# A fused Flamingo layer: the fourth pass's larger mask goes ahead of the residual addition on VectorE

## The chip, the cores and the metric

The kernel runs on one core of one Trainium2 chip. The metric is the device time of one execution in microseconds (us), the median over the runs. Engines are called as in the profile: PE is TensorE's matmul row, PEld its weight loads, DVE VectorE, ACT ScalarE, POOL GpSimd, SP SyncE; DVEq is the sequencer of VectorE, on which register instructions run.

## The reference

The layer is gated cross attention followed by a gated mixture of experts. Attention weights come from sparsemax (a projection on the simplex: scores minus a threshold tau, clipped at zero) in place of softmax.

```
x = x + tanh(g_xattn) * xattn(layernorm(x), ctx, ctx)      # 2 x 1024 tokens, D = 256, 16 heads, 77 context rows
    attn = sparsemax(q k^T / sqrt(16));  out = (attn v) Wo + bo
x = x + tanh(g_ffn) * ffn(layernorm(x))                    # 8 experts, top 1, capacity 384 rows, exact gelu
```

## The kernel before, in words

Setup (to about 75 us) projects the context and the queries and guesses each threshold. The attention stage (about 75 to 285 us) is the one that the change touches. The expert stage follows, with its own queues and tiles.

**The attention stage.** The tokens stand in two streams, one for each batch element, s = 0 and 1, of eight chunks with 128 tokens each. For a chunk, the scores of all heads stand in PSUM as ten tiles of 128 columns: key rows on the partitions, tokens along the columns. The threshold is found by Newton steps: four passes (`PASSES = 4`) per chunk. Each pass k does this:

- ScalarE writes `r = relu(S)` as 16-bit numbers (`relu(i, s, k, n)`, L627).
- VectorE writes the mask `msk = r > 0` (`mask(i, s, k, n)`, L895), from pass 2 on.
- TensorE adds up r and msk over the rows of each head, into the X bank of the stream (`summed`, L1316 to L1330; its matmuls stand under L1170, the helper that issues them).
- VectorE takes the Newton step (`newton`, L909 to L931) and writes it to `partsT`.
- TensorE adds the step to the scores (`move`, L1332 to L1337).

Each of these works on two pieces, `PIECES = ((0, 4), (4, NT))` with NT = 10. So piece n = 0 has 512 columns and piece n = 1 has 768; piece 1 is the larger one. After the fourth pass the outputs are formed (`weighted`, `completed`), corrected on VectorE (`corrected`), turned by TensorE (`turn_out`, L1368) and copied by ScalarE (`turned_out`, L631). TensorE projects them (`project`, L1374), and VectorE adds the residual (`added`, L951 to L956: `x1 = tg * X + x`, shown in the profile as x<-X,tg,x).

**What sets the order.** There is no scheduler. Each engine's block calls `half(f, i, l, j)` from `halves_of_chunks` (L430), and the order of calls in it is the order of its queue. A half starts chunk i of stream f, takes chunk j of the other stream l through passes 3 and 4, and finishes the outputs of stream f's chunk before (prev). One trip of the loop has two halves: the first has f = 0 and l = 1, called kind A here; the second has f = 1 and l = 0, kind B. A last half without a new chunk (i is None) follows with f = 0 and l = 1. The engines meet by semaphores alone: a `wait_ge` ahead of an instruction holds it and what stands behind it in the queue. In the loop the values waited for, and the addresses of the chunk, come from registers, which cost instructions of their own.

Around the change the queues are these, in one half:

- ScalarE: turned_out(prev, f), relu(j, l, 4, 1), relu(i, f, 1, 0), relu(j, l, 4, 0).
- TensorE: move(j, l, 3, 1), two score tiles and guessed(i, f, 0), project(prev, f), move(j, l, 3, 0), summed(i, f, 1, 1 and 0), summed(j, l, 4, 1 and 0), move(i, f, 1, ...), move(j, l, 4, 0).
- VectorE: newton(j, l, 3), added(prev, f), mask(j, l, 4, 1), mask(j, l, 4, 0), newton(i, f, 1), newton(j, l, 4).

Two waits matter most. `added` waits for the projection (`fast.y`), and `summed(i, f, 1, 1)` waits for `added` (`fast.x1`, L1317), since it writes the X bank that `added` reads:

```
                if k == 1 and n == 1:
                    pe.wait_ge(fast.x1[s], i + 1)
                if k > 1:
                    pe.wait_ge(fast.mask[s], fast.masked(i, k, n))
```

Of the kernel before, what the change touches and what calls it, by code (L numbers as in the profile page):

```python
# [118 lines left out]
def flamingo_layer(nc, x_d, ctx_d, gx_d, gf_d, wq_d, bq_d, wk_d, bk_d, wv_d, bv_d, wo_d, bo_d,  # L119
                   rw_d, w1_d, b1_d, w2_d, b2_d, cst_d, sel_d, neg_d, out_d):  # L120
    with ExitStack() as ctx:
# [601 lines left out]
        def _(dve):  # L723
# [98 lines left out]
            def products(j):  # L822
                dve.wait_ge(s_qh, j + 1)
                for g in range(DH):
                    dve.wait_ge(s_cq, j * DH + g + 1)
                    nc.vector.tensor_tensor(qcq[:, g, j * 512:(j + 1) * 512], spread_bank[g],
                                            qh[:, g, j * 512:(j + 1) * 512], ALU.mult).then_inc(s_qq, 1)

            def guess(j):
                dve.wait_ge(s_sdT, j + 1)  # L830
                nc.vector.tensor_scalar(tau0[0:2 * Q, j * 512:(j + 1) * 512], sdT, GUESS[0], GUESS[1], ALU.mult, ALU.add)
                nc.vector.tensor_scalar(slope[j // 2][:, j % 2 * 512:(j % 2 + 1) * 512], sdT, SLOPE[0], SLOPE[1],
                                        ALU.mult, ALU.add).then_inc(s_t0, 1)
# [43 lines left out]
            def logits_of_input():  # L877

                dve.wait_ge(s_lr, 1)
                nc.vector.tensor_copy(woe[:, :, D:XW], router_wo).then_inc(s_rt, 1)  # L880
                nc.vector.tensor_tensor(oh[:], wide(mv[:, :, 0]), row(router_sum), ALU.mult).then_inc(s_rt, 1)
                dve.wait_ge(s_rt, 2)
                nc.vector.tensor_tensor(t3[:], t3[:], oh[:], ALU.add).then_inc(s_rt, 1)
                dve.wait_ge(s_rt, 3)
                nc.vector.scalar_tensor_tensor(xe[:, :, D:XW], row(router_bo), tg[:, 0:1], t3[:], ALU.mult, ALU.add).then_inc(s_rt, 1)
                dve.wait_ge(s_rt, 4)
# [3 lines left out]
            def mask(i, s, k, n):  # L890


                cols = slice(PIECES[n][0] * P, PIECES[n][1] * P)
                dve.wait_ge(fast.relu[s], fast.ready(i + 1, k, n))
                nc.vector.tensor_scalar(mh[:, s, cols], rh[:, s, cols], 0.0, FLOOR if k <= PASSES else 0.0, ALU.is_gt, ALU.max).then_inc(fast.mask[s], 1)  # L895
# [7 lines left out]
            def left_out(i, s):  # L903
                mask(i, s, PASSES + 1, 0)
                low(i, s, 0)
                low(i, s, 1)
                mask(i, s, PASSES + 1, 1)

            def newton(i, s, k):  # L909


                link = links[s]
                link.at(fast.links * i + max(k - 2, 0))
                dve.wait_ge(fast.sum[s], PASSES * i + k)
                lower, upper = slice(0, 2 * Q), slice(2 * Q, 4 * Q)

                def inverted(part):
                    return nc.vector.tensor_scalar(inverse[part, s, :].bitcast(I32), count[s].bitcast(I32), -1.0, float(ONE_OVER), ALU.mult, ALU.add)  # L918

                if k == 1:  # L920
                    by = slope[s][:, bass.ds(i * P, P)]
                else:
                    by = inverse[lower, s, :]
                    link(inverted(lower))
                if k < PASSES:
                    nc.vector.scalar_tensor_tensor(partsT[lower, s, :], total[s], -1.0, by, ALU.add, ALU.mult).then_inc(fast.step[s], 1)
                else:
                    link(inverted(upper))
                    nc.vector.scalar_tensor_tensor(way[lower, s, :], total[s], -1.0, by, ALU.add, ALU.mult)
                    link(nc.vector.scalar_tensor_tensor(scaled[lower, s, :], count[s], -1.0, inverse[upper, s, :], ALU.mult, ALU.mult))  # L930
                    nc.vector.scalar_tensor_tensor(partsT[lower, s, :], scaled[lower, s, :], 2.0, way[lower, s, :], ALU.add, ALU.mult).then_inc(fast.step[s], 1)  # L931

            def corrected(i, s):

                out, moved = (ap.rearrange("p (h e) -> p h e", e=HW) for ap in (X[s][:, OUT_AT:OUT_AT + OW], S[s][:, 0:OW]))
                link = links[s]
                link.at(fast.links * i + PASSES + 1)
                dve.wait_ge(fast.fsum[s], i + 1)
                link(nc.vector.tensor_scalar(cnt[:, s, :].unsqueeze(2), moved[:, :, HD:HW], 1.0, None, ALU.max))
                link(nc.vector.reciprocal(cnt[:, s, :], cnt[:, s, :]))  # L940
                dve.wait_ge(fast.offs[s], i + 1)
                nc.vector.scalar_tensor_tensor(delta[:, s, :].unsqueeze(2), out[:, :, HD:HW], -1.0, cnt[:, s, :].unsqueeze(2),  # L942
                                               ALU.add, ALU.mult).then_inc(fast.delta[s], 1)
                dve.wait_ge(fast.delta[s], i + 1)
                nc.vector.tensor_tensor(shift[:, s].rearrange("p (h d) -> p h d", d=HD), moved[:, :, 0:HD],
                                        delta[:, s, :].unsqueeze(2).to_broadcast([P, H, HD]), ALU.mult).then_inc(fast.mv[s], 1)
                dve.wait_ge(fast.mv[s], i + 2)
                nc.vector.tensor_tensor(exact[:, s].rearrange("p (h d) -> p h d", d=HD), out[:, :, 0:HD],
                                        shift[:, s].rearrange("p (h d) -> p h d", d=HD), ALU.subtract).then_inc(fast.fix[s], 1)

            def added(i, s):  # L951
                c = i + CB * s
                dve.wait_ge(fast.y[s], i + 1)
                dve.wait_ge(s_xb, i + CB * s + 1)
                nc.vector.scalar_tensor_tensor(x1e[:, bass.ds(c, 1), :], X[s][:, OUT_AT:OUT_AT + XW].unsqueeze(1), tg[:, 0:1],  # L955
                                               xe[:, bass.ds(c, 1), :], ALU.mult, ALU.add).then_inc(fast.x1[s], 1)  # L956

            def measured(i, s):
                c = i + CB * s
                dve.wait_ge(fast.x1[s], i + 2)  # L960
                nc.vector.bn_stats(stats[:, bass.ds(c, 1), :].squeeze(1), x1[:, bass.ds(c, 1), :].squeeze(1)).then_inc(s_st, 1)

            def half(f, i, l, j):
                first = i == 0 if isinstance(i, int) else False
                prev = CB - 1 if i is None else i - 1
                if not first:
                    left_out(prev, f)
                if j is not None:
                    mask(j, l, 3, 1)
                    mask(j, l, 3, 0)  # L970
                if not first:
                    corrected(prev, f)
                if j is not None:
                    newton(j, l, 3)
                if not first:
                    added(prev, f)
                if j is not None:
                    mask(j, l, 4, 1)
                    mask(j, l, 4, 0)
                if first and f == 0:  # L980
                    products(3)
                if i is not None:
                    newton(i, f, 1)
                if first and f == 0:
                    guess(3)
                    logits_of_input()
                if j is not None:
                    newton(j, l, 4)
                if i is not None:
                    mask(i, f, 2, 1)  # L990
                    mask(i, f, 2, 0)
                if not first:
                    measured(prev, f)
                if i is not None:
                    newton(i, f, 2)

            dve.wait_ge(s_zero, 64)
            halves_of_chunks(dve, half)
            left_out(CB - 1, 1)
            corrected(CB - 1, 1)  # L1000
# [596 lines left out]
```

## Time and profile before

| what | us |
|---|---|
| median of three runs | 490.3 |
| lowest and highest of the three | 486.44, 490.43 |
| the profiled execution, its own time | 490.4 |
| its span, first to last instruction | 488.6 |

The own time is 1.8 us more than the span, which lies around the instructions. Starts in the rows are counted from the start of the span. A time in a row of the timeline is followed by the length, the engine, the line, what it writes and reads, how many, and in square brackets the idle time of the engine ahead of it with what ended it.

### The profile page before, as it was taken

To read this page: it belongs to the slowest core of one execution; us is meant where nothing else is said; L and a number is where in the kernel's file an instruction comes from. 1 tells how busy PE (TensorE), PEld (TensorE's weight loads), DVE (VectorE), ACT (ScalarE), POOL (GpSimd) and SP (SyncE) were. 2 spreads that over 40 slices of the span, in tenths; PEclk is the share of its full clock that TensorE was granted. 3 is DMA by queue.
4 is the path that set the end of the run, shared out by engine and by line. 5 is a ranking of instruction groups with operands and counts; after the bars stand their busy time and mean duration, and the time that the engine had idled before them with its cause. 6 is when DMAs were issued, how large, how long until landed. Compare 5 with 4: busy or idle time off the path is not lost.

```text
span 488.6 us, 11386 instructions
## 1 busy us (share of the span) xinstructions
PE 368.5 (75%) x4326; PEld 291.9 (60%) x4326; DVE 296.2 (61%) x825; ACT 246.4 (50%) x449; POOL 76.4 (16%) x135
## 2 busy tenths in 40 slices
PE   2979987888888888888887620049999999999920
PEld 2779875767766666666665410027767767767610
DVE  6764534666777777777676544126676677667315
ACT  1224634555555555555555229017777677777500
POOL 5075500000000000000000005700211220220220
PEclk9957988899899999999999655559999999999975
DMA  8994000000000000000000001243436536610029
GB/s 254 346 378 180 1 1 1 3 3 0 0 0 0 0 0 0 0 0 0 0 0 1 0 4 61 106 153 131 135 122 240 182 84 231 230 62 0 34 68 307
DMA packets 25810, 40.53 MB, mean 83 GB/s; under 512 B 1877, under 2 KB 21694, under 8 KB 25275
## 3 DMA queue, kind: packets, MB, share of 16 engines
q1 hardware_dynamic: 22992, 34.14, 20.8%
q0 software_dynamic: 1920, 5.31, 2.9%
q10 hardware_dynamic: 875, 0.78, 0.6%
q8 instruction: 14, 0.23, 0.2%
q14 instruction: 9, 0.07, 0.0%
HBM read 27.47 MB, written 12.75 MB: 82 GB/s over the span
## 4 chain that ended last, share of the span: by engine, by line
PE 50%; DVE 27%; issue 13%; ACT 4%; DMA 3%; DVEq 1%; ACTq 1%; POOLq 0%; POOL 0%; SPq 0%
PE S L1170 15%; PE S L1534 8%; PE S L1546 8%; PE X L1170 7%; DVE rlo L901 4%; PE X L1374 4%; PE S L1237 3%; DVE hT L918 3%; DVE qT L1124 2%; ACT hT L709 2%; DVE eo L1137 2%; DVE x L955 2%; DMA qT<-token_rows 1%; DMA b1r<-b_dram 1%; PE X L1228 1%
## 5 line engine op out<-in xcount | busy, mean ns | idle before, releaser
L627 ACT ACTIVATE r<-S 128x768 f16<-128x768 f32 (+1 forms) x160 | 107.3, 702 | 95.7 <-PE S L1170 95.7
L1546 PE MATMUL S<-r,qT 128*128 128x256 f16 x384 | 73.8, 274 | 7.3 <-DVE qT L1124 7.3
L1170 PE MATMUL S<-partsT,nega 128*128 128x128 bf16 x640 | 56.2, 229 | 18.1 <-DVE partsT L931 14.7
L707 ACT ACTIVATE qT<-S,b1e 128x384 f16<-128x384 f32 x64 | 37.1, 580 | 63.6 <-PE S L1534 63.6
L1124 DVE TENSOR_TENSOR qT<-hT,qT 128x384 f16<-128x384 f32 x64 | 35.6, 557 | 50.1 <-ACT hT L709 50.1
L1170 PEld LDWEIGHTS S<-partsT,nega 128*128 128x128 bf16 x640 | 41.1, 102 | 30.9 <-DVE partsT L931 17.5
L1546 PE MATMUL S<-w2l,qT 128*128 128x256 f16 x192 | 52.5, 273 | 0.0
L1546 PEld LDWEIGHTS S<-r,qT 128*128 128x128 f16 x384 | 37.6, 98 | 21.7 <-DVE qT L1124 11.9
L1170 PE MATMUL S<-qT,KB 128*128 (+1 forms) x320 | 48.5, 294 | 1.7 <-DVE of_rows L875 1.7
L557 POOL DMA_INDIRECT token_rows<-eo,place x24 | 24.7, 1030 | 129.8 <-DVE eo L1137 124.9
L1534 PE MATMUL S<-xh,KB 128*128 128x384 f16 x128 | 42.5, 332 | 2.1 <-issue 2.1
L1170 PEld LDWEIGHTS S<-qT,KB 128*128 128x128 f32 x320 | 41.6, 201 | 1.7 <-issue 1.7
L1534 PE MATMUL S<-xh,VB 128*128 128x384 f16 x128 | 42.5, 332 | 0.0
L1534 PE MATMUL S<-xl,KB 128*128 128x384 f16 x128 | 42.5, 332 | 0.0
L895 DVE TENSOR_SCALAR msk<-r 128x512 f16<-128x512 f16 (+1 forms) x128 | 37.3, 318 | 7.5 <-ACT r L627 5.0
L1170 PE MATMUL X<-r,indq 128*32 128x128 f16 x640 | 31.2, 224 | 12.8 <-DVE x L955 9.0
L709 ACT ACTIVATE hT<-S,b1e 128x384 f32<-128x384 f32 x64 | 36.6, 572 | 0.0
L541 POOL TENSOR_TENSOR rest<-delta 128x16 f32<-128x16 f32 x16 | 3.4, 215 | 209.6 <-DVE delta L942 209.6
L955 DVE SCALAR_TENSOR_TENSOR x<-X,tg,x 128x264 f32 (+1 forms) x16 | 7.9, 493 | 44.4 <-PE X L1374 44.4
L1170 PEld LDWEIGHTS X<-r,indq 128*32 128x32 f16 x640 | 19.6, 96 | 22.7 <-issue 16.2
L1523 PE MATMUL X<-cst,bufr 128*128 128x128 f32 x48 | 7.2, 292 | 27.6 <-issue 27.6
L1170 PE MATMUL X<-msk,indq 128*32 128x128 f16 x480 | 26.1, 226 | 0.0
(195 smaller groups left out, 692.6 us busy)
## 6 DMA issues: line engine op xcount, KB each, us to landing
w<-w_dram SPq DMA_DIRECT2D x16, 1024.0 KB, 10.2
dispatch_rows<-x SPq DMA_DIRECT2D x2, 1584.0 KB, 15.7
bufr<-dispatch_rows SPq DMA_DIRECT2D x8, 396.0 KB, 5.3
x<-x_dram SPq DMA_DIRECT2D x4, 512.0 KB, 10.9
token_rows<-x SPq DMA_DIRECT2D x2, 1024.0 KB, 10.7
qT<-token_rows SPq DMA_DIRECT2D x4, 512.0 KB, 6.1
out_dram<-x SPq DMA_DIRECT2D x4, 512.0 KB, 4.1
b2b<-b_dram SPq DMA_DIRECT2D x8, 128.0 KB, 4.6
```

The source lines that it names most:

```text
L557: gp.indirect_dma_start(out=y_d, out_offset=bass.IndirectOffsetOnAxis(ap=place[:, e % 2, t:t + 1], axis=0), in_=eo[:, e % 2, t, :], in_off ...
L627: nc.scalar.activation(rh[:, s, a * P:b * P], S[s][:, a * P:b * P], ACT.Relu).then_inc(fast.relu[s], 1)
L707: nc.scalar.activation(hh[:, f, :], bank, ACT.Gelu, bias=b1e[:, s, f:f + 1], scale=1 / WS)
L709: nc.scalar.activation(hT[:, f % 2, :], bank, ACT.Gelu, bias=b1e[:, s, f:f + 1], scale=1 / WS).then_inc(s_ge, 1)
L895: nc.vector.tensor_scalar(mh[:, s, cols], rh[:, s, cols], 0.0, FLOOR if k <= PASSES else 0.0, ALU.is_gt, ALU.max).then_inc(fast.mask[s], 1)
L901: nc.vector.scalar_tensor_tensor(rlo[:, s, cols], S[s][:, cols], 0.0, rh[:, s, cols], ALU.max, ALU.subtract).then_inc(fast.low[s], 1)
L955: nc.vector.scalar_tensor_tensor(x1e[:, bass.ds(c, 1), :], X[s][:, OUT_AT:OUT_AT + XW].unsqueeze(1), tg[:, 0:1], xe[:, bass.ds(c, 1), :], ...
L1124: nc.vector.tensor_tensor(hl[:, f, :], hT[:, f % 2, :], hh[:, f, :], ALU.subtract).then_inc(s_hl, 1)
L1170: return mm(out, lhsT, rhs, start=first, stop=True, skip_group_check=True)
L1374: last = mm(X[s][:, OUT_AT:OUT_AT + XW], oT[:, s, g, :], woe[:, g, :], start=g == 0, stop=g == DH - 1)
L1534: last = mm(S[0][:, (f % 2) * 512:(f % 2) * 512 + CAP], w1_part(w, s, k, f), r[:, s, k, :], start=n == 0, stop=n == len(products) - 1)
L1546: last = mm(S[1][:, 512 * t:512 * t + D], h[:, f, t * P:(t + 1) * P], w2_part(w, s, f), start=f == 0 and n == 0, stop=f == FT - 1 and n == 2)
```

## The change

The call of mask(j, l, 4, 1), the mask over the 768 columns of piece 1 in the fourth pass, moves ahead of added(prev, f) in VectorE's queue. Mask (4, 0) stays behind it. No instruction is added or taken away, no wait changes its value, and the queues of the other engines are as before.

```diff
                 if j is not None:
                     newton(j, l, 3)
+                if j is not None:
+                    mask(j, l, 4, 1)
                 if not first:
                     added(prev, f)
                 if j is not None:
-                    mask(j, l, 4, 1)
                     mask(j, l, 4, 0)
```

The places where both calls stand in one half are 15: seven halves of kind A, seven of kind B, and the last half. The queue of VectorE in a half of kind A before; a_relu1 is the semaphore that ScalarE raises for stream 1, a_y0 the one that the projection raises for stream 0, a_sum0 and a_sum1 are those of TensorE's sums:

```order
 L926 SCALAR_TENSOR_TENSOR partsT<-X,hT 64x128 [waits a_link1]
 L955 ISA [waits s_xb,a_y0]
 L955 SCALAR_TENSOR_TENSOR x<-X,tg,x 128x264
 L894 REGISTER_ALU
 L895 TENSOR_SCALAR msk<-r 128x768 [waits a_relu1]
 L894 REGISTER_ALU
 L895 TENSOR_SCALAR msk<-r 128x512 [waits a_relu1]
 L914 ISA
 L926 ISA [waits a_sum0]
 L926 SCALAR_TENSOR_TENSOR partsT<-X,scale 64x128
```

And the same place with the change:

```order
 L926 SCALAR_TENSOR_TENSOR partsT<-X,hT 64x128 [waits a_link1]
 L894 REGISTER_ALU
 L895 TENSOR_SCALAR msk<-r 128x768 [waits a_relu1]
 L955 ISA [waits s_xb,a_y0]
 L955 SCALAR_TENSOR_TENSOR x<-X,tg,x 128x264
 L894 REGISTER_ALU
 L895 TENSOR_SCALAR msk<-r 128x512 [waits a_relu1]
 L914 ISA
 L926 ISA [waits a_sum0]
 L926 SCALAR_TENSOR_TENSOR partsT<-X,scale 64x128
```

The mask of 768 columns and the register instruction for its wait now stand between the step of the third pass (partsT) and the addition (x); the addition has only the mask of 512 columns right behind it.

On the same engine in a half of kind B, where stream 0 is the one in its fourth pass and the addition is stream 1's, the difference of the two queues is this:

```order
 L926 SCALAR_TENSOR_TENSOR partsT<-X,hT 64x128 [waits a_link0]
+L894 REGISTER_ALU
+L895 TENSOR_SCALAR msk<-r 128x768 [waits a_relu0]
 L954 REGISTER_ALU [waits a_y1]
 L955 ISA [waits s_xb]
 L955 SCALAR_TENSOR_TENSOR x<-X,tg,x 128x264
-L894 REGISTER_ALU
-L895 TENSOR_SCALAR msk<-r 128x768 [waits a_relu0]
 L894 REGISTER_ALU
```

The same two instructions move here; two register instructions, of which the first waits for the projection (a_y1), stay directly ahead of the addition.

## Rows read from the trace of the kernel before

**Rows 1.** The profile page's first part: busy us (share), instructions.
```profile
span 488.6 us, 11386 instructions
...
PE 368.5 (75%) x4326; PEld 291.9 (60%) x4326; DVE 296.2 (61%) x825; ACT 246.4 (50%) x449; POOL 76.4 (16%) x135
```

**Rows 2.** Costliest groups on the page: busy, mean ns | idle before, releaser.
```profile
L955 DVE SCALAR_TENSOR_TENSOR x<-X,tg,x 128x264 f32 (+1 forms) x16 | 7.9, 493 | 44.4 <-PE X L1374 44.4
```

**Rows 3.** Chain that ended last, half of kind A: start, us, what.
```profile
196.51 0.96 PE X L1374 x4
...
197.50 0.08 DVEq L955
...
197.64 0.50 DVE x L955
...
198.28 0.47 PE X L1170 x10
...
198.88 0.06 DVE partsT L926
...
199.23 0.27 DVE hT L918
```

**Rows 4.** Timeline of kind A, narrow windows; DVE, ACT, last matmuls of summed(4, 0).
```profile
194.67 0.28 DVE L926 SCALAR_TENSOR_TENSOR partsT<-X,hT 64x128 bf16<-64x128 f32 x1
195.82 0.81 ACT L627 ACTIVATE r<-S 128x768 f16<-128x768 f32 x1
...
197.64 0.49 DVE L955 SCALAR_TENSOR_TENSOR x<-X,tg,x 128x264 f32 x1 [2.68 <-PE X L1374]
197.72 0.60 ACT L627 ACTIVATE r<-S 128x512 f16<-128x512 f32 x1 [0.57 <-PE S L1170]
198.05 0.35 DVE L895 TENSOR_SCALAR msk<-r 128x768 f16<-128x768 f16 x1
198.35 0.30 DVE L895 TENSOR_SCALAR msk<-r 128x512 f16<-128x512 f16 x1
198.88 0.28 DVE L926 SCALAR_TENSOR_TENSOR partsT<-X,scale 64x128 bf16<-64x128 f32 x1 [0.24 <-PE X L1170]
198.90 0.22 PE L1170 MATMUL X<-msk,indq 128*32 128x128 f16 x2
199.19 0.62 DVE L918 TENSOR_SCALAR hT<-X 64x128 int32<-64x128 int32 x2
```

**Rows 5.** Timeline of kind B, narrow windows; the same instructions.
```profile
258.00 0.81 ACT L627 ACTIVATE r<-S 128x768 f16<-128x768 f32 x1
...
259.89 0.60 ACT L627 ACTIVATE r<-S 128x512 f16<-128x512 f32 x1 [0.57 <-PE S L1170]
259.90 0.49 DVE L955 SCALAR_TENSOR_TENSOR x<-X,tg,x 128x264 f32 x1 [2.77 <-PE X L1374]
260.31 0.35 DVE L895 TENSOR_SCALAR msk<-r 128x768 f16<-128x768 f16 x1
260.57 0.29 DVE L895 TENSOR_SCALAR msk<-r 128x512 f16<-128x512 f16 x1
261.10 0.22 PE L1170 MATMUL X<-msk,indq 128*32 128x128 f16 x2
261.14 0.28 DVE L926 SCALAR_TENSOR_TENSOR partsT<-X,r 64x128 bf16<-64x128 f32 x1 [0.28 <-PE X L1170]
261.45 0.62 DVE L918 TENSOR_SCALAR hT<-X 64x128 int32<-64x128 int32 x2
```

**Rows 6.** Timeline of the last half: ACT, DVE.
```profile
270.24 0.81 ACT L627 ACTIVATE r<-S 128x768 f16<-128x768 f32 x1 [0.40 <-PE S L1170]
...
272.11 0.49 DVE L955 SCALAR_TENSOR_TENSOR x<-X,tg,x 128x264 f32<-128x264 f32 x1 [2.78 <-PE X L1374]
...
273.06 0.29 DVE L895 TENSOR_SCALAR msk<-r 128x512 f16<-128x512 f16 x1 [0.19 <-ACT r L627]
```

**Rows 7.** Chain that ended last, in the last half.
```profile
272.43 0.61 ACT r L627
...
273.50 0.32 PE X L1170 x8
```

## The prediction, made before the changed kernel was timed

> **What bounds the kernel now.** I read the page first, then the chain of waits over one half, then the timeline of the same half engine by engine. On the page TensorE is the busiest engine with 368.5 us of a span of 488.6 [rows 1], but no engine is full, so the attention stage is bound by a chain that passes from engine to engine. The page's costliest groups show where VectorE stands in it: the addition (x) has 44.4 us of idle time ahead of it, in 16 places, so 44.4 / 16 = 2.8 us each, and all of it is ended by the projection on TensorE [rows 2]. That is the gap into which the change puts a mask.
>
> The chain of one half says what the end of that gap is worth [rows 3]. The projection ends at 196.51 + 0.96 = 197.47. A register instruction of VectorE that waits for it runs at 197.50, the addition at 197.64, the ten matmuls of summed(i, f, 1) at 198.28, the Newton step of pass 1 (partsT) at 198.88, and the step of pass 4 (hT) behind it. Neither mask of pass 4 is in this chain. Whatever makes the addition later makes the half later one for one; what frees VectorE behind the addition helps only if something in the chain waits for VectorE there.
>
> **What the moved mask costs where it lands.** It runs 0.35 us in either kind of half [rows 4, 5]. It needs relu(j, l, 4, 1), which in the half of kind A ends at 195.82 + 0.81 = 196.63 [rows 4]. From the end of a relu to the start of a mask that waited for it takes about 0.03 us: in the half of kind A the mask of 512 columns starts at 198.35, and its relu ended at 197.72 + 0.60 = 198.32 [rows 4]; in the last half 273.06 against 272.43 + 0.61 = 273.04 [rows 6, 7]. So the moved mask would run from 196.66 to 197.01. VectorE has nothing else there: partsT ended at 194.67 + 0.28 = 194.95 and the addition starts at 197.64 [rows 4]. The margin is 197.64 - 197.01 = 0.63 us. The register instruction that waits for the projection ran at 197.50 [rows 3]; behind the mask's own start at 196.66 it still has 0.84 us to get into place.
>
> In the half of kind B the relu ends at 258.00 + 0.81 = 258.81, the mask would run from 258.84 to 259.19, and the addition starts at 259.90: margin 0.71 us [rows 5]. In the last half the relu ends at 271.05, the mask at 271.43, and the addition starts at 272.11: margin 0.68 us [rows 6]. These margins are stable by structure, since the relu and the projection both follow from the same earlier step on TensorE, in a fixed order. So the insertion costs 0 in all 15 places. The cover is the wait for the projection; without it each half would lose up to the mask's 0.35 us.
>
> **What its removal behind the addition brings.** Three things could start earlier.
>
> - Mask (4, 0). In the half of kind A it starts 0.03 us behind its relu, so it is held by ScalarE already: gain 0 [rows 4]. In the half of kind B its relu ends at 259.89 + 0.60 = 260.49, so it could start at 260.52 in place of 260.57: 0.05 us earlier [rows 5]. In the last half it is held by its relu again [rows 6, 7]: gain 0.
> - The Newton step of pass 1. It had 0.24 us (kind A) and 0.28 us (kind B) of idle VectorE ahead of it and was released by TensorE [rows 4, 5]. The masks do not hold it: gain 0.
> - The sums of pass 4 and, behind them, the Newton step of pass 4 (hT, L918). The last matmuls of these sums end at 198.90 + 0.22 = 199.12 (kind A) and 261.10 + 0.22 = 261.32 (kind B). hT starts at 199.19 and 261.45, 0.07 and 0.13 us behind them, but in both cases 0.03 us behind the end of the step ahead of it on VectorE, 198.88 + 0.28 = 199.16 and 261.14 + 0.28 = 261.42 [rows 4, 5]. The constant distance speaks for VectorE as what holds it, not the sums.
>
> So the 0.05 us of the half of kind B most likely stop at hT. I bound this from both sides: no gain where VectorE holds hT, and 7 x 0.05 = 0.35 us where the sums do. I take 0, since the distance of 0.03 us is the nearer row.
>
> The Trainium skill gives a reason for that distance. Its page "VectorE: DVE Perf Modes", section "Two Vector instructions with no wait between them", says that a VectorE instruction whose input starts in another group of 32 partitions than the last read of that memory starts only when all earlier ones have finished. hT reads the counts, in the upper partitions of X, and the step ahead of it reads the totals in the lower ones, so it would be held. The trace agrees as far as it goes: hT follows the end by 0.03 us, while the mask of 768 columns starts 0.08 us ahead of the addition's end, 198.05 against 198.13 [rows 4]. By that rule the gain in the half of kind B is 0; without it, up to the 0.35 us above.
>
> The sum goes against the profiled execution's own time, 490.4 us (span 488.6 plus 1.8 around it): 490.4 + 15 x 0 - 0 = 490.4. This execution stands 0.1 us above the median of the three runs, so I predict 490.3.
>
> **The rivals.**
>
> Slower, by an addition that comes late. The mask now stands ahead of the addition and holds the queue while it waits for relu(j, l, 4, 1). If that relu, or register work behind the mask, ends too late, the addition moves, and with it summed(1), the Newton step and the half. It decides once the relu ends more than 0.63 us (kind A) or 0.71 us (kind B) later than now [rows 4, 5]. The price at full length is the mask's 0.35 us in each of the 14 halves in the loop, 4.9 us: 495.3 us. A weak form is one step like the register instruction's, 197.50 to 197.64 or 0.14 us [rows 3], coming to lie behind the projection's wait: 14 x 0.14 = 2.0, so 492.4. For it speaks only that the queue is in order; against it speak the margins.
>
> The Trainium skill backs its mechanism: "Perfetto Trace Analysis", section "Per-engine timelines", says that VectorE's queue is strictly first in, first out, so the addition cannot pass a waiting mask. The rows of before agree in order, and no row of before shows a mask waiting there.
>
> Faster, by VectorE being relieved. If the 0.35 us behind the addition were in the way of the Newton step, for example through the handing on of the addition's signal, the gain would be 14 x 0.35 = 4.9 us: 485.5 us. The idle 0.24 and 0.28 us ahead of that step, ended by TensorE [rows 4, 5], speak against it.
>
> A little faster, by the sums of pass 4. If hT does follow these sums, the half of kind B brings 0.35 us in all, and with an equal 0.05 us in the half of kind A 0.7 us: 489.7 us. This lies inside what a measurement leaves open.
>
> That the mask does not run earlier at all is excluded by the order of the queue; it can only be late.
>
> **How the numbers follow.** No change (490.0 to 490.4): 0.80. A little faster (489.7 or near): 0.09. The weak form of the late addition (to 492.4): 0.05. The relieved VectorE: 0.03. The late addition at full length: 0.03. The measurement of this kernel can tell about 1%, 4.9 us, from no change. The two large cases sit at that bound, and the rest stays inside it. A run of this kernel can also come out low by itself: the three runs of before reach from 486.44 to 490.43. I therefore give faster 0.04, same 0.93, slower 0.03. The range goes from the lowest run less the bound of the gain, 486.44 - 0.35 = 486.1, to the weak form of the late addition, 492.4.
>
> **What would show it.** In the changed kernel's timeline the mask of 768 columns starts about 1.7 us behind partsT (196.66 - 194.95), with ScalarE's relu as its releaser, and the idle time of VectorE directly ahead of the addition falls from 2.7 or 2.8 us to 0.63 (kind A), 0.71 (kind B) and 0.68 (last half). The distance from the projection's end to the addition stays 0.17 us in the half of kind A (197.47 to 197.64), and that from the addition to the Newton step of pass 1 stays 198.88 - 197.64 = 1.24 us. If the addition starts later against the projection, the slower rival holds; if the Newton steps of pass 1 or 4 come nearer to the addition, one of the faster ones does. I am wrong if the half of either kind changes its length by over 0.1 us.

## The result, and the profile after

| | kernel before | changed kernel |
|---|---|---|
| median of 22 runs each, us | 490.51 | 490.41 |
| lowest to highest, us | 485.05 to 493.17 | 481.51 to 493.12 |
| the profiled execution, its span, us | 490.4, 488.6 | 482.04, 480.2 |

The comparison gives a ratio of 0.9874, 95% interval 0.983 to 0.9918, while the medians differ by 0.02%. The ratio compares only runs within 1.5% of each kernel's own fastest one; that is 21 of the 22 runs of before (fastest 485.05) but 6 of the 22 of the changed kernel (fastest 481.51), so it sets one group of the changed kernel's runs against nearly all of before's.

Two things have to be explained: whether the moved mask does anything, and where the 8.4 us between the two profiled spans come from.

**The place of the change.** VectorE in a half of kind A of the changed kernel, from the timeline (start, us, line, operation, in brackets the idle time ahead and what ended it):

```profile
190.74 0.36 DVE L895 TENSOR_SCALAR msk<-r 128x768 f16<-128x768 f16 x1 [1.71 <-ACT r L627]
191.71 0.49 DVE L955 SCALAR_TENSOR_TENSOR x<-X,tg,x 128x264 f32 x1 [0.61 <-PE X L1375]
192.42 0.29 DVE L895 TENSOR_SCALAR msk<-r 128x512 f16<-128x512 f16 x1 [0.22 <-ACT r L627]
192.95 0.28 DVE L926 SCALAR_TENSOR_TENSOR partsT<-X,scale 64x128 bf16<-64x128 f32 x1 [0.24 <-PE X L1171]
193.27 0.62 DVE L918 TENSOR_SCALAR hT<-X 64x128 int32<-64x128 int32 x2
```

And in a half of kind B, the same view:

```profile
202.98 0.36 DVE L895 TENSOR_SCALAR msk<-r 128x768 f16<-128x768 f16 x1 [1.72 <-ACT r L627]
204.04 0.49 DVE L955 SCALAR_TENSOR_TENSOR x<-X,tg,x 128x264 f32 x1 [0.70 <-PE X L1375]
204.66 0.29 DVE L895 TENSOR_SCALAR msk<-r 128x512 f16<-128x512 f16 x1
205.28 0.28 DVE L926 SCALAR_TENSOR_TENSOR partsT<-X,r 64x128 bf16<-64x128 f32 x1 [0.33 <-PE X L1171]
205.60 0.62 DVE L918 TENSOR_SCALAR hT<-X 64x128 int32<-64x128 int32 x2
```

The mask starts 1.71 us behind partsT, and 0.61 and 0.70 us of idle time stay ahead of the addition, in place of 2.68 and 2.77 [rows 4, 5]. From the addition to the Newton step of pass 1 it is 192.95 - 191.71 = 1.24 us in kind A, as in [rows 4]; in kind B 1.24, as in [rows 5]. From the addition to hT it is 1.56 in both kinds, against 1.55. The distance from an addition to the next in the same stream, one trip of the loop, is 24.96 to 24.98 us in the undisturbed trips of both profiles; so are called here the trips behind the first one in which TensorE's granted clock stays at its upper level. So within the loop the change moved 0.35 us of VectorE's work and nothing else.

The groups of the addition and of the masks in the list of costliest groups (busy, mean ns, idle time ahead), to be set beside [rows 2]:

```profile
L955 DVE SCALAR_TENSOR_TENSOR x<-X,tg,x 128x264 f32 (+1 forms) x16 | 7.9, 492 | 12.6 <-PE X L1375 12.6
L895 DVE TENSOR_SCALAR msk<-r 128x512 f16<-128x512 f16 (+1 forms) x128 | 38.3, 319 | 35.0 <-ACT r L627 31.7 <-issue 1.3
```

and the group of the masks in the kernel before:

```profile
L895 DVE TENSOR_SCALAR msk<-r 128x512 f16<-128x512 f16 (+1 forms) x128 | 37.3, 318 | 7.5 <-ACT r L627 5.0
```

VectorE's idle time ahead of the additions fell from 44.4 to 12.6 us. Ahead of the masks it rose from 7.5 to 35.0, of which ScalarE's relu ends 31.7. The same wait now stands under another name.

**Where the 8.4 us lie.** Counting from addition to addition in the two profiles:

| stretch | before, us | after, us | difference |
|---|---|---|---|
| start to the first addition | 97.07 | 91.73 | 5.34 |
| first addition to the last one in the loop | 162.83 | 162.24 | 0.59 |
| to the addition of the last half | 12.21 | 11.15 | 1.06 |
| to the sixteenth addition, behind the halves | 12.22 | 12.00 | 0.22 |
| from there to the end of the span | 204.2 | 203.1 | 1.1 |

The largest part, 5.34 us, lies ahead of the first addition, and the first moved mask starts at 90.75 in the changed kernel. What runs before it is the same program in both. In the setup the first products of the queries show it. TensorE's timeline, the lines of these products alone (eight matmuls each), the changed kernel:

```profile
31.44 2.05 PE L1238 MATMUL S<-xnT,wq 128*128 128x128 f32 x8
34.46 1.82 PE L1238 MATMUL S<-xnT,wq 128*128 128x128 f32 x8
36.73 1.06 PE L1238 MATMUL S<-xnT,wq 128*128 128x128 f32 x8
```

and the kernel before:

```profile
31.45 2.06 PE L1237 MATMUL S<-xnT,wq 128*128 128x128 f32 x8
34.47 1.92 PE L1237 MATMUL S<-xnT,wq 128*128 128x128 f32 x8
37.35 1.92 PE L1237 MATMUL S<-xnT,wq 128*128 128x128 f32 x8
40.23 1.92 PE L1237 MATMUL S<-xnT,wq 128*128 128x128 f32 x8
43.11 1.22 PE L1237 MATMUL S<-xnT,wq 128*128 128x128 f32 x8
44.78 1.06 PE L1237 MATMUL S<-xnT,wq 128*128 128x128 f32 x8
```

Both start at 31.44 and 31.45 and go at half pace, 1.92 us for eight in place of 1.06. The changed kernel's profile gets to full pace at about 36, the other at about 43. The windows view of the kernel before, then of the changed kernel (the third number from the end is the granted clock):

```profile
24.00:34.00 10.00, 7.10 (x36) 6.86 (x35) 5.85 (x26) 1.98 (x6) 6.74 (x35) 0.62 1.03 383
34.00:44.00 10.00, 10.00 (x52) 10.00 (x53) 5.87 (x8) 3.53 (x11) 7.97 (x14) 0.53 0.82 316
```

```profile
24.00:34.00 10.00, 6.85 (x35) 6.71 (x33) 5.84 (x26) 1.99 (x6) 6.75 (x35) 0.59 1.04 377
34.00:44.00 10.00, 10.00 (x83) 9.85 (x84) 7.31 (x10) 5.47 (x17) 9.17 (x15) 0.90 0.74 288
```

The clock fell from its upper level, 2.4 GHz, to the lower, 1.2 GHz, within an idle stretch of TensorE of about 3 us that ends at 27.3 in both (it reads 0.87 from 24.0 to 27.2 and 0.50 from 27.3 to 31.0 in the profile of before), and came back while TensorE was busy without a break, 7 us later in the one profile than in the other.

The setup is not all of it. The last product of the queries starts at 64.02 in the kernel before and at 60.50 in the changed one, so the setup accounts for 3.5 of the 5.34 us. The other 1.8 lie between there and the first addition, where the granted clock falls again for short stretches: its mean is 0.84 from 64 to 97 us in the one profile, 0.95 from 60.5 to 91.7 in the other. The 0.59 us in the loop lie in two overlapping trips, one of each stream, of 25.64 and 25.56 us in the profile of before, over a stretch where the granted clock's mean is 0.86 (122 to 134 us). The last half differs in the same way: the projection's matmuls there take 647 ns each in the profile of before (the first 750), where the granted clock reads 0.50, and 386 in the changed kernel's (the first 442). What makes the 1.1 us of the last stretch is not shown; over all thirteen profiles that stretch takes 202.9 to 204.2 us, with either order.

**The last half.** With TensorE at full pace the margin that I had counted there is gone. The changed kernel:

```profile
263.80 1.11 PE L1375 MATMUL X<-wo,oT 128*128 128x264 f32 x4
...
264.84 0.36 DVE L895 TENSOR_SCALAR msk<-r 128x768 f16<-128x768 f16 x1 [1.45 <-ACT r L627]
265.12 0.49 DVE L955 SCALAR_TENSOR_TENSOR x<-X,tg,x 128x264 f32<-128x264 f32 x1
265.17 0.60 ACT L627 ACTIVATE r<-S 128x512 f16<-128x512 f32 x1 [0.36 <-PE S L1171]
...
265.80 0.29 DVE L895 TENSOR_SCALAR msk<-r 128x512 f16<-128x512 f16 x1 [0.20 <-ACT r L627]
...
266.58 0.62 DVE L918 TENSOR_SCALAR hT<-X 64x128 int32<-64x128 int32 x2 [0.49 <-PE X L1171]
```

The order of before at full pace, from the run warm2_before that is described below (its other line numbers come from an edit in the setup):

```profile
261.42 1.11 PE L1383 MATMUL X<-wo,oT 128*128 128x264 f32 x4
...
262.56 0.49 DVE L955 SCALAR_TENSOR_TENSOR x<-X,tg,x 128x264 f32<-128x264 f32 x1 [1.55 <-PE X L1383]
...
264.20 0.62 DVE L918 TENSOR_SCALAR hT<-X 64x128 int32<-64x128 int32 x2 [0.49 <-PE X L1170]
```

In the changed kernel the projection ends at 264.91, and the addition starts only at 265.12, overlapping the end of the mask: 0.21 us behind the projection, in place of 0.03 in the order of before. So it waited about 0.2 us for the mask. No price follows, since mask (4, 0) waits for the relu that ends at 265.77 anyway: hT starts 1.67 us behind the projection's end in both orders.

### The profile page after: what moved, and what is told of

It reads as the page before. It is cut to its first block, busy times and chain, and to the rows that moved or that the text cites. A ratio compares the mean times of both kernels' runs of the same rounds, so it can differ in the third digit from the quotient of the medians.

```text
span 480.2 us, 11386 instructions
## 1 busy us (share of the span) xinstructions
PE 360.0 (75%) x4326; PEld 283.4 (59%) x4326; DVE 298.8 (62%) x825; ACT 246.4 (51%) x449; POOL 76.8 (16%) x135
## 4 chain that ended last, share of the span: by engine, by line
PE 48%; DVE 29%; issue 13%; ACT 4%; DMA 3%; DVEq 1%; ACTq 1%; POOLq 0%; POOL 0%; SPq 0%
PE S L1171 14%; PE S L1535 8%; PE S L1547 8%; PE X L1171 7%; DVE rlo L901 4%; PE X L1375 3%; DVE hT L918 3%; PE S L1238 3%; DVE qT L1125 2%; ACT hT L709 2%; DVE eo L1138 2%; DVE x L955 2%; DMA b1r<-b_dram 1%; DVE x L1162 1%; DVE xl L1119 1%
## 5 line engine op out<-in xcount | busy, mean ns | idle before, releaser
L1171 PE MATMUL S<-partsT,nega 128*128 128x128 bf16 x640 | 53.4, 222 | 18.4 <-DVE partsT L931 14.8
L895 DVE TENSOR_SCALAR msk<-r 128x512 f16<-128x512 f16 (+1 forms) x128 | 38.3, 319 | 35.0 <-ACT r L627 31.7
L1171 PEld LDWEIGHTS S<-partsT,nega 128*128 128x128 bf16 x640 | 38.9, 98 | 30.9 <-DVE partsT L931 17.5
L1171 PEld LDWEIGHTS S<-qT,KB 128*128 128x128 f32 x320 | 40.6, 197 | 1.7 <-issue 1.7
L918 DVE TENSOR_SCALAR hT<-X 64x128 int32<-64x128 int32 x64 | 18.8, 293 | 9.9 <-PE X L1171 8.3
```

The costliest lines, as they stand in the source:

```text
L1171: return mm(out, lhsT, rhs, start=first, stop=True, skip_group_check=True)
```

## The experiments

**The kernel before against itself, and the changed kernel again.** No edit. The theories: A, the moved mask does nothing and the spread comes from TensorE's pace in the setup; B, the moved mask brings 1.3%.

again_before: 

> The kernel before, unchanged, timed against itself. Theory A (the moved mask does nothing; the 8.4 us between the two profiles come from when TensorE's granted clock falls and returns around idle places of the setup, which differs from run to run): its runs spread over the same 482 to 493 us as the two kernels did, a ratio away from 1 by up to 1% can come out by chance, and a second profile of it differs from the first by several us ahead of the first addition (x at 97.07 there). Theory B (the moved mask itself brings 1.3%, some 6 us): ratio 1.00, no run below 485, the first addition again near 97 us.

again_after: 

> The changed kernel, unchanged, once more. Theory A: median within 0.5% of the kernel before on the same chip, trips of the loop (addition to addition of the same stream) 24.96 us as in both profiles, and the place of the first addition anywhere from 91 to 97 us. Theory B: median about 484, ratio about 0.987, with shorter trips or a shorter last half in every profile.

Measured on one chip: the kernel before as an experiment has a median of 491.32 us (6 runs, 491.14 to 493.56), and the same program as the base 490.92 (23 runs, 482.29 to 494.02). The ratio is 1.0125, 95% interval 1.0048 to 1.0203. A program came out 1.25% slower than itself with an interval that leaves out 1, as wide from 1 as the change was to the other side. Its base also ran down to 482.29, the changed kernel's low group. The changed kernel again has a median of 491.22 (6 runs, 482.08 to 493.92). Theory B falls: neither its ratio nor its bound of 485 holds. First additions stand at 98.96 and 98.27, farther out than the 97 that I had as the upper end, and the undisturbed trips are 24.96 to 24.98.

One thing stays open here. Runs of 483 us or less came out 5 times in 28 with the changed order and 4 times in 73 with the order of before. That both orders have them equally often is not shown; no mechanism for a difference is seen in the profiles, since the setup, where they differ most, lies ahead of the first moved mask.

The profile of again_before shows a long setup of another form. TensorE's timeline, the lines of two products of ten matmuls each and of the first turned input:

```profile
21.78 4.47 PE L1212 MATMUL S<-vs,sel 77*128 77x256 f32 x10
26.48 4.58 PE L1212 MATMUL S<-vs,sel 77*128 77x256 f32 x10
32.12 1.16 PE L1228 MATMUL X<-cst,xn 128*128 128x128 f32 x4 [0.21 <-DVE xn L813]
```

In the two profiles of the comparison the ten matmuls take 2.43 and 2.38 us, and the first turned input is at 27.3. Here TensorE goes at half pace from the start to about 45 us. The windows view of this run does not show it:

```profile
16.00:26.00 10.00, 10.00 (x25) 5.64 (x24) 6.57 (x19) 2.55 (x4) 0.00 (x0) 1.00 1.02 415
```

The granted clock reads 1.00 there, and the lengths say half. The Trainium skill, page "TensorE: Matmul & The Clock Gate", section "Seeing it yourself", warns that the clock's events in a profile have been seen to be unreliable. This trace bears that out in part: what fails is a gap, not an entry. Its first entry of the clock stands at 45.4 us, where the lengths change too, and the view reads 1.00 ahead of it. So the pace is better taken from the lengths of a fixed product, here 4.47 against 2.43 us under the same reading.

**Work for TensorE in idle places of the setup.** Edit, for both orders, in three places (`warm`), with 10, 6 and 8 matmuls:

```diff
             pe.wait_ge(s_kc, 2)
+            busy(X[0][:, 0:256], 10)
             turn_input(0)
...
+            busy(X[0][:, 0:256], 6)
             for u in range(2):
                 pe.wait_ge(s_qc[u], CB + 1)
...
                     move(i, f, 1, 0)
+                if first and f == 0:
+                    busy(X[1][:, 0:256], 8)
```

where `busy(out, count)` issues `mm(out, ident, cst[:, 0:256])` count times.

warm_before: 

> The kernel before with 24 matmuls of no use in three idle places of TensorE (10 ahead of the first turned input, 6 behind the last queries, 8 between the first move and the sums of pass 2 of the first chunk), so that the clock should not fall there. Theory A: granted clock 1.00 from 24 to 60 us in place of 0.5 in part, the first addition at 90 to 91 us, 5 us or more faster than the kernel before (about 484), and runs closer together. If the clock falls all the same, no gain.

warm_after: 

> The changed kernel with the same 24 matmuls. Theory A: within 0.3% of warm_before (1.5 us), since the clock no longer differs between them. Theory B: 1.3% or 6 us faster than warm_before.

Medians of 12 runs each: 488.07 for the order of before (481.73 to 491.27), 489.15 for the changed one (482.53 to 490.96), 0.2% apart, against 490.92 for the kernel before; ratios 1.0004 (0.9932 to 1.0077) and 0.9962 (0.9873 to 1.0052). The two orders agree, but the runs did not come closer together, and the gain of 5 us that theory A expected is not shown: 3 us in the medians, with a ratio of 1.0004. Runs of 483 us or less are 4 of 12 in the order of before and 3 of 12 in the changed one. In the profile of warm_before the later matmuls keep full pace, with the first addition at 90.36; in that of warm_after the long form of the setup is there (ten matmuls of the setup in 4.47 us), and the first addition is at 98.84. So these fills came too late: in the long form TensorE had not come up to full pace at all by then. Ten matmuls also took 4.48 us in place of the 2.9 that were idle; each stands as two in the trace.

The second form (`warm2`) adds work to the first idle place and takes less in the others (5, 3 and 4):

```diff
             pe.wait_ge(s_cst, 16)
+            busy(X[0][:, 0:256], 1)
             pe.wait_ge(s_ctx, 16)
...
             last.then_inc(s_cxT, 1)
+            busy(X[0][:, 0:256], 5)
             pe.wait_ge(s_small, 16 * 6)
```

warm2_before: 

> The kernel before with 18 matmuls of no use, now also in the first idle place of TensorE (1 behind the constants' arrival, 5 behind the turned context at 5.7 us, 5, 3 and 4 in the three later places). Theory A': where the time goes is when TensorE's pace rises for the first time in the setup (near 16 us in the short profiles, 37 to 45 us in the long ones); with work in the first idle place it rises early in every run, so the long runs near 490 go, the runs lie within 1% of each other, near 479 to 481. If the rise does not hang on that idle place, runs spread as before over 481 to 491.

warm2_after: 

> The changed kernel with the same 18 matmuls. Theory A': median within 0.3% of warm2_before, and the loop's trips 24.96 us in both. Theory B (the moved mask brings 1.3% itself): some 6 us below warm2_before.

Both were timed twice, the second time under these expectations:

warm2b_before: 

> The order of before with the 18 matmuls, once more, for more runs: near 480 to 482, spread 477 to 487.

warm2b_after: 

> The changed order with the 18 matmuls, once more. If the moved mask does nothing: with the runs of both times together its median within 0.5% (2.4 us) of warm2_before's, with either sign. If it brings 1.3%: 6 us below.

| | first time, 6 runs: median (range) | second time, 6 runs | both |
|---|---|---|---|
| order of before | 480.10 (479.52 to 483.12) | 485.11 (474.77 to 487.48) | 482.0 |
| changed order | 482.50 (477.02 to 486.51) | 483.22 (478.59 to 487.69) | 482.6 |
| kernel before beside them | 489.77 | 489.80 | |

The two orders' medians lie 0.6 us or 0.1% apart over 12 runs each, with the sign against the change the first time and for it the second. Theory B is gone for this base too. The fill itself is worth 1.5%, 482 against 489.8: ratio 0.9819 (0.9778 to 0.986) for the order of before the first time, 0.9787 (0.973 to 0.9845) and 0.9883 (0.9798 to 0.9967) for the changed one. This is the version that beats both kernels, in either order. But the spread stayed at 10 to 13 us, so that theory A' in its strong form, a quick setup in every run, fell. In warm2_before TensorE came to full pace at once (ten matmuls in 2.42 us at 16.47), in warm2_after it did not (the lines of the added matmuls and of the two products of ten alone):

```profile
5.66 4.48 PE L1178 MATMUL X<-cst 128*128 128x256 f32 x10
19.77 4.47 PE L1220 MATMUL S<-vs,sel 77*128 77x256 f32 x10
24.47 4.58 PE L1220 MATMUL S<-vs,sel 77*128 77x256 f32 x10
29.69 2.68 PE L1178 MATMUL X<-cst 128*128 128x256 f32 x10
```

**Both masks ahead of the addition.** Is the addition in the chain at all?

```diff
                     mask(j, l, 4, 1)
+                if j is not None:
+                    mask(j, l, 4, 0)
                 if not first:
                     added(prev, f)
-                if j is not None:
-                    mask(j, l, 4, 0)
```

> Both masks of pass 4 ahead of the addition. If the addition is in the chain as the prediction has it, it now waits for relu(4, 0) and mask (4, 0): in the half of kind A it starts at about 198.6 by the count of the profile of before in place of 197.64, 0.9 to 1.0 us later, in kind B about 0.8 later, and a trip of the loop takes about 1.8 us longer, 26.7 for 24.96. If VectorE's queue were no chain there, the trip would stay at 24.96.

One run, 507.0 us; trips of 26.75 to 26.77 us in four of the six, 1.80 longer (the first takes 26.86, and one in which the granted clock falls 28.01). VectorE in a half of kind A:

```profile
207.77 0.36 DVE L895 TENSOR_SCALAR msk<-r 128x768 f16<-128x768 f16 x1 [1.71 <-ACT r L627]
209.45 0.29 DVE L895 TENSOR_SCALAR msk<-r 128x512 f16<-128x512 f16 x1 [1.32 <-ACT r L627]
209.67 0.49 DVE L955 SCALAR_TENSOR_TENSOR x<-X,tg,x 128x264 f32 x1
210.91 0.28 DVE L926 SCALAR_TENSOR_TENSOR partsT<-X,scale 64x128 bf16<-64x128 f32 x1 [0.75 <-PE X L1171]
```

The second mask waits 1.32 us for ScalarE with the addition behind it. The addition starts 3.89 us behind partsT of the third pass in place of 2.97 [rows 4], and in the half of kind B 3.92 in place of 3.06: 0.92 + 0.86 = 1.78 us for a trip that is 1.80 longer. What delays the addition is paid one for one. And with no mask left behind the addition, the Newton step still comes 1.24 us behind it and hT 1.56 (211.23), so the masks behind the addition held neither.

**The mask made twice, behind the addition and ahead of it.** The first copy goes to a buffer that is overwritten before it is read, so only time is added. The edit to the order of before is the one below; the other does the same to the changed order.

```diff
+                if copies == 2:
+                    nc.vector.tensor_scalar(rlo[:, s, cols], rh[:, s, cols], 0.0, FLOOR, ALU.is_gt, ALU.max)
...
-                    mask(j, l, 4, 1)
+                    mask(j, l, 4, 1, 2)
```

twice_behind: 

> The order of before with the mask (4, 1) made twice, behind the addition (the first copy goes to a buffer that is overwritten later, so the output is the same). It puts 0.28 us more on VectorE there. By the prediction the masks behind the addition had little or no slack on the way to the sums of pass 4: 0.03 us of the step hT's start in kind A, 0.13 in kind B. So a trip becomes longer by about 0.2 + 0.2 = 0.4 us (25.4 for 24.96). If that place is not in the chain at all, 0.

twice_ahead: 

> The changed order with the mask (4, 1) made twice ahead of the addition (the first copy to a buffer that is overwritten later). The margin there was 0.63 us in kind A and 0.71 in kind B, the second mask takes 0.28 more, so 0.35 and 0.43 are left: trips stay 24.96, and the idle time directly ahead of the addition falls to about 0.34 and 0.43 us. If the margin were not real, trips become 0.5 us longer.

Behind: one run, 488.0 us, and the undisturbed trips are 24.96 to 24.99. My expectation of 25.4 missed (the first two trips do take 25.42, but the granted clock falls in both: its mean is 0.83 from 108 to 118 us). The delay did come up to hT (kind A):

```profile
195.84 0.49 DVE L957 SCALAR_TENSOR_TENSOR x<-X,tg,x 128x264 f32 x1 [2.68 <-PE X L1376]
196.25 0.35 DVE L896 TENSOR_SCALAR rlo<-r 128x768 f16<-128x768 f16 x1
196.52 0.56 DVE L897 TENSOR_SCALAR msk<-r 128x768 f16<-128x768 f16 x2
197.08 0.28 DVE L928 SCALAR_TENSOR_TENSOR partsT<-X,scale 64x128 bf16<-64x128 f32 x1
197.52 0.62 DVE L920 TENSOR_SCALAR hT<-X 64x128 int32<-64x128 int32 x2 [0.15 <-PE X L1172]
...
200.00 0.29 DVE L920 TENSOR_SCALAR hT<-X 64x128 int32<-64x128 int32 x1
```

hT starts 197.52 - 195.84 = 1.68 us behind the addition in place of 1.55, held now by the sums on TensorE. The next hT (the last line, pass 2 of the new chunk) is 4.16 us behind the addition; in the kernel before it is 4.15. So 0.13 us were swallowed between the two. Where, TensorE's sums of pass 2 in the kernel before show:

```profile
200.81 0.40 PE L1170 MATMUL S<-partsT,nega 128*128 128x128 bf16 x4 [0.86 <-DVE partsT L931]
...
201.26 0.22 PE L1170 MATMUL X<-r,indq 128*32 128x128 f16 x2
201.27 0.22 PE L1170 MATMUL X<-msk,indq 128*32 128x128 f16 x2
201.44 0.23 PE L1170 MATMUL X<-r,indq 128*32 128x128 f16 x2
```

Between 201.27 and 201.44 the sums of the second piece wait, 0.17 us where the pairs otherwise follow at 0.05 or 0.06. In the run with the mask made twice the pairs follow without that gap. So the Newton step of pass 4 has at least 0.13 us to spare. That the path that sets this half goes over the step of pass 1 is inferred from this and was not timed by itself.

Ahead: one run, 489.76 us, undisturbed trips 24.97 to 24.98, and 0.34 (kind A) and 0.43 us (kind B) of idle time left ahead of the addition, the numbers expected. The margin is real.

## Why the prediction was right or wrong

- **The margin of the insertion** was 0.63, 0.71 and 0.68 us in the prediction. It measured 0.61 and 0.70 in the loop, and the doubled mask took 0.28 of it without a price. In the last half the 0.68 did not hold: it was read from a stretch where TensorE went at half pace, and at full pace the mask delayed the addition by about 0.2 us. The sentence that the margins are stable by structure was wrong there; the price was 0 all the same, by the relu behind it.
- **No gain behind the addition** held: trips of 24.96 us in both orders. The reason was only half of it. I said that VectorE holds hT and that this stops the gain. hT is nearly free of the sums, as said, but even a hT that comes 0.13 us later costs nothing. I had also put hT into the chain because the listing of the chain names it; that listing follows the last releaser at each step and does not say how much the next one had to spare.
- **The rule from the Trainium skill** on held instructions ("VectorE: DVE Perf Modes", section "Two Vector instructions with no wait between them"): hT still starts 0.04 us behind the end of partsT in both kinds of half of the changed kernel. That agrees, but decided nothing, as the 0.35 us that it was to exclude were covered by the spare time above.
- **The rival of a late addition** was right as a mechanism and had its price: with both masks ahead, 1.80 us for each trip. It needed a wait that ends behind the projection, which mask (4, 1) does not have in the loop. The first-in-first-out rule of the Trainium skill ("Perfetto Trace Analysis", section "Per-engine timelines") agrees with these rows: 1.32 us of waiting with the addition behind.
- **What failed** is the step from the sum to what a comparison would show: "The measurement of this kernel can tell about 1%, 4.9 us, from no change", and the low end of the range, "the lowest run less the bound of the gain, 486.44 - 0.35 = 486.1". The term behind both that was mis-sized is the program's own spread: I took it from three runs, 486.44 to 490.43, as 4 us, and 73 runs of the kernel before reach from 482.29 to 494.02, 11.7 us. The changed kernel's reach from 481.51 to 493.92. Few of them are low, and a comparison that rests on low runs can give 1.25% between a program and itself. The median of the changed kernel, 490.41, is 0.1 us from the predicted 490.3; the ratio of 0.987 is explained by none of my cases. The sum took 490.4 as a fixed base, and its part ahead of the first addition alone came out between 91.73 and 98.96 us. What the profiles tie the spread to, TensorE's pace in the setup and in short stretches behind it, was in the profile of before (the granted clock of 0.53 to 0.62 between 24 and 44 us, shown above), and I did not read that stage. That the median came out so near is no merit of the sum alone: most runs lie near 490 to 491, and the profiled execution that I started from was one of them.

What sets the moment at which TensorE comes up to full pace in the setup stays open. Filling the first idle place did not settle it in two of four profiles.

## What to carry to other kernels

A gap in one engine's queue that is ended by another engine can take in work for nothing, and that is also all that it gives: the gain must come from what stood behind, and there the question is whether the next step in the chain waits for it. Before a change of under 1% is judged, time the unchanged kernel against itself, and compare a repeating distance inside the trace (here from addition to addition, 24.96 to 24.98 us where the clock does not fall) in place of the whole time. Two profiles that differ ahead of the first changed instruction differ for another reason than the change.

## What the runs showed of the hardware

- The same program's setup took three forms: TensorE at full pace from about 16 us with a fall within the idle stretch near 25 us and a return at 36 or at 43, or half pace from the start to about 45 us. The first additions stood at 91.73, 97.07, 98.27 and 98.96 us, with short falls of the granted clock between the setup and there as well.
- The granted clock of a trace read 1.00 over a stretch in which ten fixed matmuls took 4.47 us in place of 2.43; the trace has no entry of the clock ahead of 45.4 us there.
- Eighteen matmuls of no use in idle places made the kernel some 1.5% faster, medians of 482 against 489.8 us.
